# A four-layer sandwich block on one core: eight shared tiles ahead of the routed ones, first projections by tiles, last batch in halves

### Which function is being tuned?

```python
x = L0_attn_x
x = x + layernorm(segment_attention(layernorm(x), Wq, Wk, Wv, Wo, betas))     # 16 heads, segments of 64, delta rule
x = x + layernorm(moe(layernorm(x)))   # 8 experts, top 1, F = 512, plus a shared expert for every row
x = x + layernorm(linear_attention(layernorm(x)))
x = x + layernorm(dense(layernorm(x)))

def linear_attention(x):                 # L1_attn; all weights 256 x 256
    q, k, v = x @ Wq.T, x @ Wk.T, x @ Wv.T
    kvt = cumsum(k * v, axis=-2) * (sqrt(256) / 512)
    return (q * kvt) @ Wo.T

def dense(x):                            # L1_ffn
    return x @ (weight * scale_weight[:, None]).T + bias
```

### What was edited?

Eight shared tiles (EARLY = 8) run ahead of the routed ones and eight after them. VectorE computes the rows' places before the third tile's hidden product, and writes the gated rows in two halves with a tile's work between. The pairs' norm work starts one tile after the routed ones instead of two. The first batch's projections are split by tiles: columns of the first 12 (or 14) tiles are projected as soon as those are there, those of the last tiles afterwards, in banks of their own. `project(1, 0)` with its running sums moves ahead of the first `project_o`. The load of batch b + 2's residual is issued before the store of batch b instead of behind it. The last batch's scales, residuals, norms, transposes, dense product and store go by halves of two tiles.

```diff
 JOBS = NT + E - 1
-EARLY = 3 * NT // 8
+EARLY = NT // 2
...
 
-        X2_FROM = 2
+        X2_FROM = 1
         X2_LAG = X2_FROM + 3
+
+        first_banks = [[work[0], work[3]], [work[1], mflat[0]], [work[2], flat[(NT // 2 + X2_LAG + LATE) % 2]]]
...
             for b in range(2):
                 sp.dma_start(x2n[:, b], x2_v[b]).then_inc(x2n_loaded[b], 16)
-            for b in range(B):
+            for b in range(B - 1):
+                if b + 2 < B:
+                    sp.wait_ge(o_used, NJ * (b + 1))
+                    sp.dma_start(x2n[:, b % 2], x2_v[b + 2]).then_inc(x2n_loaded[b % 2], 16)
                 sp.wait_ge(x4_ready, b + 1)
                 sp.dma_start(out_v[b], x4[:, b % 2]).then_inc(x4_stored[b % 2], 16)
-                if b + 2 < B:
-                    sp.dma_start(x2n[:, b % 2], x2_v[b + 2]).then_inc(x2n_loaded[b % 2], 16)
-            for par in range(2):
-                sp.wait_ge(x4_stored[par], 16 * (B // 2))
+            last = (B - 1) % 2
+            for jj in range(2):
+                sp.wait_ge(x4_ready, B + jj)
+                sp.dma_start(out_v[B - 1][:, 2 * jj:2 * jj + 2], x4[:, last, 2 * jj:2 * jj + 2]).then_inc(x4_stored[last], 16)
+            sp.wait_ge(x4_stored[1 - last], 16 * (B // 2))
+            sp.wait_ge(x4_stored[last], 16 * (B // 2 + 1))
...
-            for k in range(4 * NT, 4 * LNS, 4):
+            for k in range(4 * NT, 4 * LNS - 4 * NJ, NJ):
                 rstds(k)
+
+            k = 4 * LNS - 4 * NJ
+            for x, n in ((0, 2), (2, 2), (4, 2), (6, 2), (8, NJ), (12, 2), (14, 2)):
+                rstds(k + x, n)
...
-            def routed_rows():
-                for t in range(NT):
+            def routed_rows(t0, t1):
+                for t in range(t0, t1):
                     dve.tensor_scalar(rows[:, t], Y[:, t], lnm[:, NT + t, 0:1], gate[:, t:t + 1],
                                       ALU.subtract, ALU.mult).then_inc(xs_ready, 1)
...
                 count_tiles()
+                place_rows()
                 hidden(2, 0)
-                place_rows()
-                routed_rows()
+                norm_row(4, 4, 0)
+                routed_rows(0, NT // 2)
+                hidden(3, 1)
+                norm_row(5, 5, 1)
+                routed_rows(NT // 2, NT)
 
             last_body(Body(H - 1), Body(H))
-            norm_row(4, 4, 0)
...
-            for n in range(3, EARLY):
+            for n in range(4, EARLY):
                 hidden(n, n % 2)
                 if n + 2 < EARLY:
                     norm_row(n + 2, n + 2, n % 2)
...
-            def scales(ready, count, k, b, kind):
-
+            def scales(ready, count, b, kind, x0=0, n=NJ):
+
+                k = done[2]
                 dve.wait_ge(ready, count)
-                dve.tensor_scalar(lnv[:, k:k + NJ], sumsq[:, kind, b], 1.0 / D, EPS, ALU.mult, ALU.add).then_inc(ln_var, 1)
+                dve.tensor_scalar(lnv[:, k:k + n], sumsq[:, kind, b, x0:x0 + n], 1.0 / D, EPS, ALU.mult, ALU.add)\
+                    .then_inc(ln_var, 1)
                 done[1] += 1
-                done[2] += NJ
+                done[2] += n
                 return k, done[1]
...
-                for x in range(NJ):
-                    dve.scalar_tensor_tensor(out=x3[:, m, x], in0=pair(mflat[x // 2])[:, x % 2], scalar=lnr[:, k + x:k + x + 1],
+                for x in range(x0, x0 + n):
+                    r = lnr[:, k + x - x0:k + x - x0 + 1]
+                    dve.scalar_tensor_tensor(out=x3[:, m, x], in0=pair(mflat[x // 2])[:, x % 2], scalar=r,
...
-                dve.wait_ge(o_used, NJ * (b + 1))
-                return ln_stats(x3[:, m])
...
-            def take_ffn(b):
+                dve.wait_ge(o_used, NJ * b + x0 + n)
+                return ln_stats(x3[:, m, x0:x0 + n], n=n)
+
+            def take_ffn(b, jj):
...
-                for jj in range(2):
-                    dve.wait_ge(f_done, 2 * b + jj + 1)
-                    if b == 0:
...
+                dve.wait_ge(f_done, 2 * b + jj + 1)
+                if b == 0 and jj == 0:
+                    dve.wait_ge(centred, 2)
+                dve.tensor_tensor(fout[:, m, 2 * jj:2 * jj + 2], pair(ffn_banks[jj]),
+                                  bias.unsqueeze(1).to_broadcast([P, 2, D]), ALU.add).then_inc(f_used, 1)
...
+            def normed(b, stats, x0=0, n=NJ):
+                ln_apply(xn3[:, b % 2, x0:x0 + n], x3[:, b % 2, x0:x0 + n], stats, xn3_ready, n)
+
 
             running_sums(0, 0)
             running_sums(0, 1)
-            for b in range(B + 1):
-                if b < B:
-                    of_o = scales(o_squared, 2 * b + 2, done[2], b, 0)
-                if b and b != B - 1:
-
-                    take_ffn(b - 1)
-                if b < B:
-                    of_x3 = make_x3(b, of_o)
-                if b == B - 1:
-                    take_ffn(b - 1)
-                if b + 1 < B:
+            running_sums(1, 0)
+            for b in range(B - 1):
+                of_o = scales(o_squared, 2 * b + 2, b, 0)
+                if b:
+                    take_ffn(b - 1, 0)
+                    take_ffn(b - 1, 1)
+                of_x3 = make_x3(b, of_o)
+                if b:
                     running_sums(b + 1, 0)
-                if b:
-                    of_f = scales(f_squared, 2 * b, done[2], b - 1, 1)
-                if b < B:
-                    ln_apply(xn3[:, b % 2], x3[:, b % 2], of_x3, xn3_ready)
-                if b + 1 < B:
-                    running_sums(b + 1, 1)
+                    of_f = scales(f_squared, 2 * b, b - 1, 1)
+                normed(b, of_x3)
+                running_sums(b + 1, 1)
                 if b:
                     make_x4(b - 1, of_f)
+
+            b = B - 1
+            of_o0 = scales(o_squared, 2 * b + 1, b, 0, 0, 2)
+            of_o1 = scales(o_squared, 2 * b + 2, b, 0, 2, 2)
+            of_x30 = make_x3(b, of_o0, 0, 2)
+            of_x31 = make_x3(b, of_o1, 2, 2)
+            normed(b, of_x30, 0, 2)
+            take_ffn(b - 1, 0)
+            normed(b, of_x31, 2, 2)
+            take_ffn(b - 1, 1)
+            of_f = scales(f_squared, 2 * b, b - 1, 1)
+            make_x4(b - 1, of_f)
+            take_ffn(b, 0)
+            of_f0 = scales(f_squared, 2 * b + 1, b, 1, 0, 2)
+            take_ffn(b, 1)
+            make_x4(b, of_f0, 0, 2)
+            of_f1 = scales(f_squared, 2 * b + 2, b, 1, 2, 2)
+            make_x4(b, of_f1, 2, 2)
...
+            def f_squares(b, jj):
+                act.wait_ge(f_used, 2 * b + jj + 1)
+                sum_squares(1, b, jj, fout[:, b % 2, 2 * jj:2 * jj + 2], f_squared)
 
             keys(0, 0)
             keys(0, 1)
-            for b in range(B):
+            keys(1, 0)
+            def turned_x3(b, jj):
+                act.wait_ge(t3_done, 2 * b + jj + 1)
+                act.copy(x3T[:, b % 2, 2 * jj:2 * jj + 2].rearrange("p j d -> p (j d)"),
+                         mflat[jj][:, 0:2 * D]).then_inc(x3T_copied, 1)
+
+            for b in range(B - 1):
                 o_squares(b)
                 if b:
-                    f_squares(b - 1)
-                if b + 1 < B:
+                    f_squares(b - 1, 0)
+                    f_squares(b - 1, 1)
+                if b:
                     keys(b + 1, 0)
-                    keys(b + 1, 1)
-                for jj in range(2):
-                    act.wait_ge(t3_done, 2 * b + jj + 1)
-                    act.copy(x3T[:, b % 2, 2 * jj:2 * jj + 2].rearrange("p j d -> p (j d)"),
-                             mflat[jj][:, 0:2 * D]).then_inc(x3T_copied, 1)
-            f_squares(B - 1)
+                keys(b + 1, 1)
+                turned_x3(b, 0)
+                turned_x3(b, 1)
+            o_squares(B - 1)
+            for jj in range(2):
+                turned_x3(B - 1, jj)
+                f_squares(B - 2, jj)
+            for jj in range(2):
+                f_squares(B - 1, jj)
...
-            for p in range(NT - EARLY - X2_LAG + 1, NT // 2):
+            x2T_groups = x2T[:, :, 0:S].rearrange("p c (g x) -> p c g x", g=NSEG)
+
+            def project_first(w, e, t0, t1, count=False):
+
+                bank = first_banks[w][e][:, 0:S].rearrange("p (g x) -> p g x", g=NSEG)[:, :, 4 * t0:4 * t1]
+                for c in range(DC):
+                    ins = pe.matmul(bank, wqkvT[:, w, c, e * P:(e + 1) * P], x2T_groups[:, c, :, 4 * t0:4 * t1],
+                                    start=(c == 0), stop=(c == DC - 1))
+                if count:
+                    ins.then_inc(qkv_done[e], 1)
+
+
+            there = NT - 4
+            for p in range(NT - EARLY - X2_LAG + 1, NT // 2 - 2):
                 turn_x2(p)
+            pe.wait_ge(x2T_copied, there // 2)
+            project_first(1, 0, 0, there)
+            project_first(2, 0, 0, there)
+            project_first(0, 0, 0, there)
+            turn_x2(NT // 2 - 2)
+            project_first(1, 1, 0, there)
+            project_first(0, 1, 0, there)
```

(147 more changed lines are left out.)

### What does the profiler show before the change?

One profiled execution on the slowest core, in us unless ns is written; L12 is line 12 of the kernel. 1 busy time (PEld: TensorE's weight loads), 2 busy tenths in 40 slices (PEclk: granted clock), 3 DMA queues, 4 the chain that ended last, 5 costly groups with the idle time before them and its releaser, 6 DMA issues.

```text
span 1188.9 us, 21672 instructions
## 1 busy us (share of the span) xinstructions
PE 1131.0 (95%) x7828; PEld 831.1 (70%) x7828; DVE 745.3 (63%) x2053; ACT 612.5 (52%) x1496; POOL 236.5 (20%) x271
## 2 busy tenths in 40 slices
PE   5989999999999999999999999999879999997995
PEld 3667887878878788787887878878556666664554
DVE  4776677877778777787777877785512111286574
ACT  5556657566575665756656566566323333332222
POOL 4212111121121211212112121110140100252111
PEclk9989999999999999999999999999989999998998
DMA  9000000000000000000000000032921111022012
GB/s 313 15 1 15 15 1 19 1 19 18 2 19 1 19 19 2 19 2 19 18 2 18 2 19 6 1 108 76 364 78 41 45 49 41 31 76 85 1 35 71
DMA packets 44232, 50.17 MB, mean 42 GB/s; under 512 B 3449, under 2 KB 39937, under 8 KB 44001
## 3 DMA queue, kind: packets, MB, share of 16 engines
q1 hardware_dynamic: 41488, 41.57, 10.7%
q0 software_dynamic: 2640, 7.21, 1.8%
HBM read 36.45 MB, written 12.32 MB: 41 GB/s over the span
## 4 chain that ended last, share of the span: by engine, by line
PE 89%; DVE 6%; issue 2%; POOL 1%; DMA 1%; ACT 1%; POOLq 0%; DVEq 0%; SPq 0%; ACTq 0%
PE work L1709 19%; PE work L2015 10%; PE work L1803 10%; PE work L1727 10%; PE readp L1818 9%; PE memp L1840 6%; PE memp L2034 5%; PE work L1753 3%; PE work L1779 3%; PE work L1739 3%; PE work L1791 2%; PE work L2201 1%; PE memp L2026 1%; PE work L1763 1%; POOL rows_by_expert L635 1%
## 5 line engine op out<-in xcount | busy, mean ns | idle before, releaser
L559 POOL TENSOR_TENSOR arena<-arena,ones_s 128x512 f32<-128x512 f32 x128 | 135.4, 1063 | 620.8 <-ACT arena L1317 428.3
L1709 PE MATMUL work<-arena,wqkv 128*128 128x512 f32 x512 | 240.9, 603 | 0.7 <-ACT arena L1290 0.7
L1338 ACT ACTIVATE arena<-readp,rden 64x128 f32<-64x128 f32 x448 | 162.3, 362 | 68.7 <-DVE rden L728 62.6
L1709 PEld LDWEIGHTS work<-arena,wqkv 128*128 128x128 f32 x512 | 90.0, 191 | 81.5 <-issue 76.6
L2015 PE MATMUL work<-arena 128*128 (+1 forms) x312 | 140.5, 592 | 0.6 <-issue 0.6
L734 DVE SCALAR_TENSOR_TENSOR delta<-readp,rden,arena 64x128 f32<-64x128 f32 x384 | 134.4, 350 | 9.6
L1317 ACT COPY arena<-work 128x512 f32<-128x512 f32 x128 | 74.8, 584 | 123.6 <-PE work L1709 123.2
L801 DVE SCALAR_TENSOR_TENSOR arena<-arena 128x512 f32<-128x512 f32 (+1 forms) x192 | 91.0, 509 | 62.3 <-POOL arena L559 38.4
L1818 PEld LDWEIGHTS readp<-mem,arena 128*128 128x128 f32 x896 | 112.7, 192 | 24.3 <-issue 23.2
L1727 PE MATMUL work<-wqkv,arena 128*128 128x128 f32 x1024 | 127.8, 278 | 0.0
L976 DVE TENSOR_TENSOR arena<-arena,work 128x512 f32<-128x512 f32 x39 | 26.8, 688 | 159.3 <-ACT arena L1510 159.3
(11 more groups left out here) (188 smaller groups left out, 1534.5 us busy)
## 6 DMA issues: line engine op xcount, KB each, us to landing
arena<-in_L_ffn_w_gate_up_dram SPq DMA_DIRECT2D x8, 1024.0 KB, 14.1
arena<-in_L_ffn_w_down_dram SPq DMA_DIRECT2D x8, 512.0 KB, 12.3
arena<-rows_by_expert SPq DMA_DIRECT2D x23, 128.0 KB, 2.0
outputs_by_expert<-arena POOLq DMA_DIRECT2D x23, 128.0 KB, 2.0
arena<-in_L_attn_x_dram SPq DMA_DIRECT2D x4, 512.0 KB, 5.7
wqkv<-in_L_attn_Wq_dram SPq DMA_DIRECT2D x16, 128.0 KB, 2.5
wqkv<-in_L_attn_Wk_dram SPq DMA_DIRECT2D x16, 128.0 KB, 2.4
wqkv<-in_L_attn_Wv_dram SPq DMA_DIRECT2D x16, 128.0 KB, 2.4
```

The costliest lines, as they stand in the source:

```text
L559: pool.tensor_tensor(plus1[:, qk], raw[:, qk, g], ones_s[:].to_broadcast([P, S]), ALU.add).then_inc(plus1_done[c], 1)
L1338: ins = act.activation(fromm[own(r + p), g % 2, jj + r], readp[r][o, p, 0:DK], ACT.Copy, scale=rden[o, i % 2, b:b + 1])
L1709: ins = pe.matmul(w[:], wqkv[:, m, qk, x], xT[:, x, g], start=(x == 0), stop=(x == DC - 1))
```

### How fast was the old version?

| | before |
|---|---|
| median of three runs | 1190.91 us (1190.06 to 1192.79) |
| profiled execution, its own time | 1190.61 us |
| its span in the trace | 1188.9 us |
| busy PE / PEld / DVE / ACT / POOL | 1131.0 / 831.1 / 745.3 / 612.5 / 236.5 us |
| mean granted TensorE clock | 0.984 |
| chain that ended last | PE 89%, DVE 6%, issue 2%, POOL, DMA and ACT 1% each |

### What was predicted before the run?

The prediction took TensorE to bound the kernel up to the routed tiles' end, with only its waits to win. Its terms summed as 1190.9 - 13 - 2 - 3.5 = 1172.4 us, range 1167 to 1180.

### Faster or slower?

The kernel now needs 1.1% less time.

| | before | after |
|---|---|---|
| median | 1190.49 us (1189.77 to 1192.79) | 1178.02 us (1177.20 to 1179.28) |
| ratio | | 0.9893 (95% interval 0.9875 to 0.9911) |
| profiled execution: its own time, its span | 1190.61, 1188.9 us | 1177.20, 1175.4 us |
| busy PE / DVE / ACT / POOL | 1131.0 / 745.3 / 612.5 / 236.5 us | 1128.2 / 745.9 / 612.4 / 237.9 us |
| mean granted TensorE clock | 0.984 | 0.989 |

The account below looks back on a forecast made before the run.

Parts of the forecast that it names:

- First step: Between shared and routed tiles: two more tiles fill TensorE's waits, earlier places bring rows forward, slow matmuls go; gain 13 us.
- Second step: First projections up to the output product: most columns projected earlier, less about 3 us of norm work; net gain 2 us.
- Third step: Last batch: halves shorten TensorE's 6.41 us wait and the final store, the residual's load comes earlier; gain 3.5 us.
- The other way: Rival: pairs' norm work becomes the limit, giving back 12.6 us, and the second batch's projection costs 5.2; about 1194 us.

### Why was the prediction right in the gain and wrong in the sum?

The kernel was forecast at 1172.4 us, 18.5 less than before; it took 1178.0, 12.5 less (ratio 0.9893, interval 0.9875 to 0.9911), inside the stated range of 1167 to 1180. By stretches of the two traces the three steps gave 13.5, -2.9 and 2.0 us, 12.6 in all; of the 5.9 us missing from the sum, 4.9 lie in the second step and 1.5 in the third, and the first gave 0.5 more.

**The main cause.** Two waits of TensorE went in the stage between the shared and the routed tiles, 3.98 us for a normed row and 6.61 us for the first sorted rows, with the slow matmuls behind both. From the third shared tile's first product to the last tile's end the stretch fell from 235.6 to 222.1 us. It takes two edits together: eight shared tiles first, alone, brought 8.6 us there, because VectorE still wrote the rows of 16 tiles (5.25 us) before it normed the fifth tile's, and TensorE waited 3.85 us for that; with that norm ahead of the rows, and the sixth tile's between their halves, the stretch was 221.6 us. Which of these two orders counts was not tried apart. The whole change without the two tiles, rows in halves included, brought 0.6 us: the sorted rows were then awaited longer, for 9.86 us.

**First step, two tiles into the waits, 13 us: right, at 13.5.** The reason given for part of it was not. The rows' places, computed ahead of the third tile's hidden product, were to bring the rows about 2.3 us forward; they brought the first gated row 1.4 us forward, to 6.25 from 7.66 us after that tile's first product. With the places where they had been, the sorted rows were only 0.24 us late, and the earlier places cost 0.5 us, since the hidden product now stands behind them and TensorE idles 0.51 us for it. What does remove the first wait, the norms of the fifth and sixth tiles ahead of gated rows, the forecast did not name, so that its size came right in part by luck. It put the end of eight tiles at 881.7; by its own rows (881.60 - 6.61 - 3.98 + 11.66) that is 882.7 before any slow matmuls are taken off. The changed kernel reached the sorted rows 33.30 us after the third tile's first product, at 881.6 in the times of before.

That VectorE takes its instructions strictly in order is also what the Trainium skill says ("TensorE: Matmul & The Clock Gate", section "Architectural detail: the array is 16× 32×32, not 1× 128×128"); the trace of the kernel with eight tiles alone agrees, with the norm of 0.40 us held behind the 5.25 us of rows.

**Second step, the first projections, a net gain of 2 us: wrong in sign, a loss of 2.9.** It took about 3 us off for one more step of norm work behind the last tile, so it counted 5 for projecting most columns early with the second batch's projection put ahead of the first output product. From the last tile's end to the first dense product the time rose from 42.5 to 45.4 us. The norm step is the term that failed most: the whole change with six tiles first won 3.3 us here (39.24), and moving the two tiles cost 6.1 (45.35). From kernel to kernel the terms are:

- The norm work. With two late tiles fewer, one more step of it falls behind the last tile. With eight tiles and halved rows alone that stretch grew by 4.15 us (46.64). The 3 us were stated without a row, and VectorE, busy in 3.13 of the 3.50 us behind the last tile, had little room to take the step in.
- The projection of the second batch ahead of the first output product. Without the division the stretch is 5.35 us longer with it (46.64 to 51.99), 1.1 of them in slower matmuls ahead of it (8.28 instead of 7.15 us for the first 12); with the division, 0.95 us. The output product put first again began 2.6 us sooner, but took 5.38 instead of 3.62 us, at a granted clock of 0.67, and the kernel was no faster as a whole.
- The division by tiles. It is worth 6.6 us with that projection ahead (45.35 against 51.99 undivided), and 2.2 without (46.64 to 44.40), so the two are not to be priced apart. It would be worth more had TensorE not waited first: the sixth pair's norm came late, TensorE was busy for 0.81 of 3.50 us, and the 12 matmuls over 12 tiles then took 6.98 us at a mean granted clock of 0.59, mostly at the lower of its two levels (1.2 and 2.4 GHz). With six tiles first, nothing was awaited there, the clock stood at 1.00, they took 4.10 us, and the whole stretch 39.2. Behind these slow matmuls the last pair's transpose also waited: its norm was done at 1081.3, it started at 1084.45.

So 4.15 + 5.35 - 6.64 = 2.86 us in this order, or 4.15 - 2.24 + 0.95 in the other. The forecast had no wait and no slow matmuls ahead of the divided projections; it met both because the two tiles that left had covered the norms. The gain of the first step was paid for in part here.

**Third step, the last batch by halves, 3.5 us: mis-sized, 2.0.** From the last output product's start to the end 28.7 became 26.7 us. The halves ran as foreseen up to the first dense product, and TensorE's wait of 6.41 us for the normed rows fell to 2.31; but the product's result then lay for 4.8 us, from 1161.45 to 1166.23, until VectorE had written the residual of the batch before, which waited for squares that ScalarE had put behind the second half's copy. With those squares one place earlier the stretch took 24.5 us, which more than makes up the missing 1.5. The 2.0 us also hang on the clock: of five traces with these halves, the one whose last matmuls were granted 0.57, that of the output product put first, needed 29.1 us, no less than before.

**The other way, 1194 us, did not come.** It had the pairs' norm work become the limit: two steps of 6.3 us behind the last tile, and the second batch's projection at its full price. Its terms (1190.9 - 13 + 12.6 + 5.2) add up to 1195.7. One more step came, and the steps behind the last tile took 5.4 and 4.5 us between the last transposes with eight tiles and halved rows alone; the division took most of the projection's price.

### What carries over to other kernels?

Before tiles are moved into a wait, ask what ends the wait and what the tiles covered where they stood: here two tiles went into 10.6 us of waits in one place and uncovered a step of norm work in another, worth 4.2 us alone and 6.1 with the whole change, and one of the two waits was another engine's order, which the two tiles alone left at 3.85 us. Price matmuls behind a wait at the clock that the trace grants after one (12 took 6.98 us behind a wait and 4.10 without), not at that of a busy stretch. When work is cut in halves, look in each engine's program for what of the batch before stands between the halves: the first half is worth nothing until its consumer's turn comes.

### What did the runs show of the hardware that was not expected?

The last batch's 24 matmul records behind the same waits of 2.31 and 0.68 us were granted 0.94 in the changed kernel and 0.57 in the one with the output product put first, whose edit lies some 50 us earlier: 5.08 or 9.20 us of work and 2.3 us at the end. For 42 us before, TensorE's starts in the two traces agree to 0.01 us, so what it did in that time does not tell them apart. Whether the edit or chance did it stays open, as each kernel has one trace. That the number of slow matmuls at a kernel's start differs from run to run of one kernel is stated by the Trainium skill ("TensorE: Matmul & The Clock Gate", Part 1, section "What's actually happening"); no run here shows it.
